# Expert stage: weights fetched by SyncE at a register's address, gathered rows used later, tile turned at quarter 0

### Which function is being tuned?

```python
def _moe(x, router_w, w1, b1, w2, b2, gamma, beta):
    logits = x_flat @ router_w                       # 8192 x 8
    gate_vals, gate_idx = jax.lax.top_k(logits, 2)
    gate_w = jax.nn.softmax(gate_vals, axis=-1)
    gates = zeros_like(logits).at[arange(N)[:, None], gate_idx].set(gate_w)
    h = gelu(einsum('nd,edf->enf', x_flat, w1) + b1[:, None, :])
    out = einsum('enf,efd->end', h, w2) + b2[:, None, :]
    res = x_flat[None, :, :] + out
    normed = (res - mean(res)) * rsqrt(var(res) + 1e-6)
    expert_out = normed * gamma[:, None, :] + beta[:, None, :]
    return einsum('end,ne->nd', expert_out, gates)

x = x + _layernorm(_moe(_layernorm(x), ...))
```

### What does the change do?

SP fetches each tile's two sets of weights with direct DMAs at an address that it loads into a register; the plan therefore leaves the tile's expert number instead of row numbers. SP's fetch for the tile three ahead stands behind the store of tile g - 2. PE turns tile g + 2 at quarter 0 instead of 2, ACT copies it at quarter 1 instead of 2 and makes the squares at quarter 2 instead of 1. A gathered chunk of batch 0 is weighed one tile later, mixed one later, and its reciprocal root, final normalisation and store come two, two and three tiles later. Routing uses three PSUM buffers instead of two, and the choice of the best two stands one chunk later on DVE.

```diff
+        def fetch_weights(g):
+            b, i = divmod(g, NT)
+            k = g % NW
+            if g >= NW:
+                sp.wait_ge(y_ready.sem, y_ready.at(0, g - NW + 1))
+                sp.sem_inc(sp_ticks.sem, 1)
+            if i == 0:
+                sp.wait_ge(slot_ready.sem, slot_ready.at(0, 2 * (b + 1)))
+                sp.sem_inc(sp_ticks.sem, 1)
+            e = nc.sync.value_load(wrow[0:1, b, i:i + 1], min_val=0, max_val=NE - 1)
+            sp.dma_start(w1s[:, k, :].bitcast(F32), w1tab[bass.ds(e * P, P), :]).then_inc(w_loaded[k].sem, 16)
+            sp.dma_start(wbuf[:, k, :], wtab[bass.ds(e * P, P), :]).then_inc(w_loaded[k].sem, 16)
...
+        for k in range(2):
+            sp.wait_ge(w_stored[k].sem, 2 * uses(2, k, NE))
+            sp.sem_inc(sp_ticks.sem, 1)
         for g in range(3):
+            fetch_weights(g)
             load_x(g)
         for g in range(ALL):
             if g + 3 < ALL:
                 load_x(g + 3)
             if g >= 2:
                 store_y(g - 2)
-            if g >= NT + 2 and g % NT - 2 in MIX_AT:
-                store(MIX_AT[g % NT - 2])
+            if g + 3 < ALL:
+                fetch_weights(g + 3)
+            if g >= NT and g % NT - 5 in MIX_AT:
+                store(MIX_AT[g % NT - 5])
...
-        def load_weights(g):
...
-            nc.gpsimd.indirect_dma_start(out=wbuf[:, k, :], out_offset=None, in_=wtab,
-                                         in_offset=bass.IndirectOffsetOnAxis(wrow[:, b, i:i + 1], 0)) \
-                .then_inc(w_loaded[k].sem, 16)
-            nc.gpsimd.indirect_dma_start(out=w1s[:, k, :].bitcast(F32), out_offset=None, in_=w1tab,
-                                         in_offset=bass.IndirectOffsetOnAxis(wrow[:, b, i:i + 1], 0)) \
-                .then_inc(w_loaded[k].sem, 16)
...
-        for g in range(4):
-            load_weights(g)
         for g in range(ALL):
...
-            if g >= 1 and g + 3 < ALL:
-                load_weights(g + 3)
             if g >= 1:
                 rstd_expert(g - 1)
-            if b == 1 and i - 1 in MIX_AT:
-                rstd_last(MIX_AT[i - 1])
+            if b == 1 and i - 3 in MIX_AT:
+                rstd_last(MIX_AT[i - 3])
...
             gelu(n)
-            if f == 1 and g >= 1:
+            if f == 1 and g + 2 < ALL:
+                take(g + 2)
+            if f == 2 and g >= 1:
                 squares(g - 1)
-            if f == 2 and g + 2 < ALL:
-                take(g + 2)
-            if f == 3 and b == 1 and i in MIX_AT:
-                weigh_first(MIX_AT[i])
+            if f == 3 and b == 1 and i - 1 in MIX_AT:
+                weigh_first(MIX_AT[i - 1])
...
-            nc.vector.tensor_scalar(owner[:, :], owner[:, :], float(NE - 1), float(P), ALU.min, ALU.mult) \
+            nc.vector.tensor_scalar(owner[:, :], owner[:, :], float(NE - 1), None, ALU.min) \
                 .then_inc(plan.sem, 1)
...
-            nc.vector.tensor_scalar(wrow[:, b, :], owner[:, :], iota_p, None, ALU.add).then_inc(slot_ready.sem, 1)
+            nc.vector.tensor_copy(wrow[:, b, :], owner[:, :]).then_inc(slot_ready.sem, 1)
...
-            for c in range(first, first + BC + 2):
+            for c in range(first, first + BC + 3):
...
-                if first <= c - 2 < first + BC:
-                    top2(c - 2)
+                if first <= c - 3 < first + BC:
+                    top2(c - 3)
...
-            if b == 1 and i - 1 in MIX_AT and g < ALL:
-                last_norm_due = MIX_AT[i - 1]
-                mix(last_norm_due)
             if b == 1 and i - 2 in MIX_AT and g < ALL:
-                last_norm(MIX_AT[i - 2])
+                mix(MIX_AT[i - 2])
+            if b == 1 and i - 4 in MIX_AT and g < ALL:
+                last_norm(MIX_AT[i - 4])
...
-                last = nc.tensor.matmul(Hb[:, c % 2, NE * t:NE * t + NE], xlnT[:, P * t:P * t + P], router[:, :],
+                last = nc.tensor.matmul(Hb[:, c % 3, NE * t:NE * t + NE], xlnT[:, P * t:P * t + P], router[:, :],
                                         start=True, stop=True)
...
             outputs(n)
-            if f == 2 and g + 2 < ALL:
+            if f == 0 and g + 2 < ALL:
                 turn_tile(g + 2)
```

More of the change, by code:

```diff
@@ L1521, in _ @@
         for c in range(BC):
-            if c not in [MIX_AT[i] for i in MIX_AT if i + 2 < NT]:
+            if c not in [MIX_AT[i] for i in MIX_AT if i + 5 < NT]:
                 store(c)
@@ L1645, in _ @@
         for c in range(BC):
-            if c not in [MIX_AT[i] for i in MIX_AT if i + 1 < NT]:
+            if c not in [MIX_AT[i] for i in MIX_AT if i + 3 < NT]:
                 rstd_last(c)
@@ L1714, in _ @@
             gelu(n)
-            if f == 1 and g >= 1:
+            if f == 1 and g + 2 < ALL:
+                take(g + 2)
+            if f == 2 and g >= 1:
                 squares(g - 1)
-            if f == 2 and g + 2 < ALL:
-                take(g + 2)
-            if f == 3 and b == 1 and i in MIX_AT:
-                weigh_first(MIX_AT[i])
+            if f == 3 and b == 1 and i - 1 in MIX_AT:
+                weigh_first(MIX_AT[i - 1])
         squares(ALL - 1)
+        for c in range(BC):
+            if c not in [MIX_AT[i] for i in MIX_AT if i + 1 < NT]:
+                weigh_first(c)
         for c in range(BC, NTC):
@@ L1747, in top2 @@
             dve.wait_ge(routed.sem, routed.at(0, c + 1))
-            logits = Hb[:, c % 2, 0:TT * NE].rearrange("p (t e) -> p t e", e=NE)
+            logits = Hb[:, c % 3, 0:TT * NE].rearrange("p (t e) -> p t e", e=NE)
             for t in range(TT):
@@ L1776, in route @@
             dve.wait_ge(plan.sem, plan.at(0, n + 4))
-            before = Hb[:, 2, 0:NE * BT].rearrange("p (e t) -> p e t", t=BT)
-            total = Hb[:, 2, NE * BT:2 * NE * BT].rearrange("p (e t) -> p e t", t=BT)
+            before = Hb[:, 3, 0:NE * BT].rearrange("p (e t) -> p e t", t=BT)
+            total = Hb[:, 3, NE * BT:2 * NE * BT].rearrange("p (e t) -> p e t", t=BT)
             flat = cum[:, :, :].rearrange("p e t -> p (e t)")
-            nc.vector.tensor_tensor_scan(flat, ones[:, :], Hb[:, 2, NE * BT:2 * NE * BT], 0.0, ALU.mult, ALU.add) \
+            nc.vector.tensor_tensor_scan(flat, ones[:, :], Hb[:, 3, NE * BT:2 * NE * BT], 0.0, ALU.mult, ALU.add) \
                 .then_inc(plan.sem, 1)
@@ L1933, in _ @@
                 low_x(g + 2)
-            if b == 1 and i - 1 in MIX_AT and g < ALL:
-                last_norm_due = MIX_AT[i - 1]
-                mix(last_norm_due)
             if b == 1 and i - 2 in MIX_AT and g < ALL:
-                last_norm(MIX_AT[i - 2])
+                mix(MIX_AT[i - 2])
+            if b == 1 and i - 4 in MIX_AT and g < ALL:
+                last_norm(MIX_AT[i - 4])
         scale(ALL - 1)
         for c in range(BC):
-            if c not in [MIX_AT[i] for i in MIX_AT if i + 1 < NT]:
+            if c not in [MIX_AT[i] for i in MIX_AT if i + 2 < NT]:
                 mix(c)
-            if c not in [MIX_AT[i] for i in MIX_AT if i + 2 < NT]:
+            if c not in [MIX_AT[i] for i in MIX_AT if i + 4 < NT]:
                 last_norm(c)
@@ L1962, in route @@
             pe.wait_ge(taken.sem, taken.at(0, c + 1))
-            pe.wait_ge(topi_ready.sem, topi_ready.at(0, TT * (c - 1)))
+            pe.wait_ge(topi_ready.sem, topi_ready.at(0, TT * (c - 2)))
             for t in range(TT):
-                last = nc.tensor.matmul(Hb[:, c % 2, NE * t:NE * t + NE], xlnT[:, P * t:P * t + P], router[:, :],
+                last = nc.tensor.matmul(Hb[:, c % 3, NE * t:NE * t + NE], xlnT[:, P * t:P * t + P], router[:, :],
                                         start=True, stop=True)
@@ L1971, in ranks @@
             picked = both[:, :, :].rearrange("p e t -> p (e t)")
-            nc.tensor.matmul(Hb[:, 2, 0:NE * BT], tri[:, :], picked, start=True, stop=True)
-            nc.tensor.matmul(Hb[:, 2, NE * BT:2 * NE * BT], ones[:, 0:P], picked, start=True, stop=True) \
+            nc.tensor.matmul(Hb[:, 3, 0:NE * BT], tri[:, :], picked, start=True, stop=True)
+            nc.tensor.matmul(Hb[:, 3, NE * BT:2 * NE * BT], ones[:, 0:P], picked, start=True, stop=True) \
                 .then_inc(ranks_mm.sem, 1)
```

### Where does the old version spend its time?

The page is one execution under the profiler, slowest core; times in us unless marked ns, Lnnn a source line. Parts: engine busy times, 40 slices in busy tenths (PEclk is TensorE's granted clock), DMA queues, the critical chain, the costliest instruction groups (busy, mean ns, idle before and its releaser), DMA issues. The chain is left out here.

```text
span 3120.4 us, 35526 instructions
## 1 busy us (share of the span) xinstructions
PE 2282.2 (73%) x8313; PEld 1090.4 (35%) x8313; DVE 2584.1 (83%) x3968; ACT 1540.8 (49%) x2698; POOL 2103.0 (67%) x1630
## 2 busy tenths in 40 slices
PE   4788777788888878787788787888874339886530
PEld 2233333333333333333333233333322238775530
DVE  3999999999999999999999999999994544444343
ACT  4556556555555565555556465556531015453320
POOL 2777768676767776777767676766662477755566
PEclk8989999888989998999889898989975559998875
DMA  6111111111111111111111111111113256664522
GB/s 207 48 28 27 28 39 43 34 29 34 41 41 34 34 27 35 34 38 31 42 34 34 35 39 43 28 34 28 34 27 95 86 198 191 206 216 128 156 76 64
DMA packets 123421, 204.92 MB, mean 66 GB/s; under 512 B 18188, under 2 KB 60424, under 8 KB 122888
## 3 DMA queue, kind: packets, MB, share of 16 engines
q1 hardware_dynamic: 104456, 128.39, 15.6%
q0 software_dynamic: 18496, 62.11, 6.5%
q10 hardware_dynamic: 256, 12.06, 1.2%
HBM read 98.67 MB, written 48.78 MB: 47 GB/s over the span
## 5 line engine op out<-in xcount | busy, mean ns | idle before, releaser
L488 POOL TENSOR_TENSOR hs<-hs,Crep 128x1024 f32<-128x1024 f32 x512 | 1239.9, 2423 | 349.3 <-DVE hs L946 328.2
L696 ACT ACTIVATE D<-D,negA 128x512 f32<-128x512 f32 x1024 | 673.8, 660 | 766.3 <-PE D L1161 751.3
L1171 PE MATMUL U<-stackU,sel 128*128 128x512 f32 x1024 | 639.4, 630 | 135.5 <-DVE dbx L931 116.0
L1161 PE MATMUL D<-stackD,sel 128*128 128x512 f32 x1024 | 508.1, 496 | 303.9 <-DVE hs L946 300.8
L931 DVE TENSOR_TENSOR dbx<-U,Brep 128x512 f32<-128x512 f32 x1024 | 679.2, 670 | 36.8 <-PE U L1171 36.5
L946 DVE TENSOR_TENSOR_SCAN hs<-D,carry,dbx 128x512 f32<-128x512 f32 x512 | 649.7, 1272 | 18.7 <-PE Y L1183 18.5
L946 DVE TENSOR_TENSOR_SCAN hs<-D,dbx 128x512 f32<-128x512 f32 x512 | 618.2, 1210 | 5.1 <-PE Y L1183 3.5
L1171 PEld LDWEIGHTS U<-stackU,sel 128*128 128x128 f32 x1024 | 208.3, 204 | 693.0 <-DVE dbx L931 467.9
L1161 PEld LDWEIGHTS D<-stackD,sel 128*128 128x128 f32 x1024 | 210.4, 205 | 627.8 <-DVE hs L946 583.4
L1183 PE MATMUL Y<-hs,red 128*32 128x512 f32 x2048 | 312.4, 682 | 3.7 <-POOL hs L488 3.7
L2004 PE MATMUL Ob<-wbuf,hT 128*128 128x128 f32 x1472 | 210.2, 288 | 85.8 <-ACT hT L1684 85.2
(11 more groups left out here) (204 smaller groups left out, 3277.5 us busy)
## 6 DMA issues: line engine op xcount, KB each, us to landing
stackD<-dhi SPq DMA_DIRECT2D x128, 128.0 KB, 2.3
stackD<-dlo SPq DMA_DIRECT2D x128, 128.0 KB, 2.4
stackU<-uhi SPq DMA_DIRECT2D x128, 128.0 KB, 2.3
stackU<-ulo SPq DMA_DIRECT2D x128, 128.0 KB, 2.4
xtile<-xg_scratch SPq DMA_DIRECT2D x46, 256.0 KB, 3.3
yg_scratch<-ytile SPq DMA_DIRECT2D x46, 256.0 KB, 2.3
xn<-in_L_attn_x SPq DMA_DIRECT2D x8, 512.0 KB, 3.9
x<-in_L_attn_x SPq DMA_DIRECT2D x8, 512.0 KB, 5.0
```

What stands on the lines that cost most here:

```text
L488: nc.gpsimd.tensor_tensor(h, h, Crep[:, u % 2:u % 2 + 1, :].to_broadcast([P, 2, CH]), ALU.mult) \
L696: nc.scalar.activation(D[:, k, :], D[:, k, :], ACT.Exp, scale=negA[:, at:at + 1]) \
L1161: nc.tensor.matmul(D[:, to, :], sel[:, k, :], stackD[:, q, :], start=True, stop=True) \
L1171: nc.tensor.matmul(U[:, s % 2, :], sel[:, k, :], stackU[:, q, :], start=True, stop=True) \
```

### What were the times without the change?

| what | value |
|---|---|
| median of 3 runs | 3123.96 us (3122.33 to 3124.57) |
| the profiled execution's own time | 3122.12 us |
| its span | 3120.4 us |
| PE busy in the span | 2282.2 us, 73% |
| DVE busy | 2584.1 us, 83% |
| ACT busy | 1540.8 us, 49% |
| POOL busy | 2103.0 us, 67% |
| mean granted clock of PE | 0.868 |

### What was expected?

PE's waits for weights, gathered rows, turned tiles and gelu were taken to hold the expert tiles at 9.5 us each. Saving 103 us there and 7 at the start, losing 3 in the tail, gave -107 us: 3017 us, between 2998 and 3052.

### Faster or slower?

Faster: a run takes 4.4% less time than it did.

The changed kernel takes 2983.26 us (median of 4 runs, 2981.87 to 2988.72) against 3123.14 us before: ratio 0.9556 (95% interval 0.954 to 0.9573), 140 us less. The profiled execution took 2984.40 us, its span is 2982.6 us.

The account below looks back on a forecast made before the run.

Parts of the forecast that it names:

- ACT's 148.2 us for gathered rows: Expert tiles' stretch before the change: ACT's total wait for gathered rows, one of three waits the change was to take on.
- 110.9 us for turned tiles: Same stretch: ACT's total wait for tiles turned by PE; turning at quarter 0 was to keep its copy from delaying a gelu.
- PE's 85.2 us: Same stretch: PE's total wait for ACT's gelu, the third wait the change was to take on.
- some 10 us of wait per chunk: Gathered output rows: using them one tile later by ACT and two by DVE exceeds this wait.
- a microsecond each: POOL's queue: claimed cost, with issue, of each of two weight gathers, which compete there with scatters and other gathers.
- A tile falls towards 7.06 us, I take 7.3: Expert tiles: 7.62 us falls towards PE's busy 7.06; 7.3 taken for weighing bursts and fuller DMA, 46 tiles 336 us, saving 103.
- 7 us more from fetching the first weights early: Ahead of the first tile: its weights can be fetched before the routing ends, saving 7 us more.
- 3 us lost in the tail: After the last tile: still bound by POOL's gathers, with two output chunks left over instead of one, 3 us lost.
- The rival, SP's queue going one by one at 13.2 us a tile: SP's in-order queue: weights, tile and store serial, 13.2 us a tile, kernel about 3290 us; slower was given 0.03.

### Why was the prediction wrong?

The prediction said: PE waits in the expert tiles, the change takes three of its waits away, a tile falls from a mean of 9.5 us to 7.3, the start gains 7 us and the tail loses 3, in sum 107 us. The kernel became 140 us faster. The direction was right, and so was the view that PE's waits in the tiles would go; but a tile was put too high, the gain at the start was put down to the wrong part, the routing counted for nothing, and the loss in the tail did not come. All four erred to the same side, and together they put the time below the range.

By the traces the span fell by 137.8 us. The tiles, from PE's first product to the end of its last, gave 122.2 us where 103 were forecast, the stretch ahead of them 13.5 where 7 were, and the stretch behind them gave 2.2 where 3 were to be lost. So 19 us of the miss lie in the tiles, 6.5 ahead of them and 5 behind them.

**The main cause.** An expert tile is now paced by PE alone: it takes 6.78 us, and PE is busy in all of them, where the 46 tiles took 9.5 us each before (436.9 us in all, now 314.7). Before, three lists that each run in order stood above that floor, in different tiles.
- POOL's list paced most of batch 0: three or four scatters, two gathers of weights and the root came to 8.0 or 9.2 us. With the weights put back on POOL alone the kernel took 3041.13 us, 58 us more.
- ACT's list stopped PE in batch 1, where a chunk's rows were weighed before they had landed. With the old place of the weighing and mixing alone put back it took 3037.51 us, 57 us more. Of the two parts that were put alone into the kernel before it was the larger: it saved 64 us, 62 of them in batch 1. The weights' move alone saved 32 us.
- The turn and ACT's copy at quarter 2 put that copy in front of a gelu and kept a tile at 7.62 us or more. With them and the old place of the squares put back the kernel took 3035.07 us, 53 us more.

With 16 us for the routing the four parts, each put back by itself, add up to 184 us, more than the 140 gained. That fits a tile that takes the longest of these lists and not their sum: as long as one is left, it hides a part of what the others gave. The weights' move shows it (32 us alone, 58 as the last part). The late use of gathered rows does not: 64 us alone and 57 as the last part are the same within the intervals. The turn and the routing were not tried alone. Cut at the reciprocal roots, 93.1 us of the gain lie in the tiles of batch 1, 30.8 us in those of batch 0 and 13.5 us ahead of the first root. Of the 93.1 us, 21.5 are PE's own busy time: the granted clock in batch 1 was 0.87 before and is 0.99 now, and a wait also costs PE some busy time, as the rows below show.

The prediction read the waits as ACT's 148.2 us for gathered rows, its 110.9 us for turned tiles and PE's 85.2 us. Of the first, 90.9 us lie after the last tile, where the change leaves them (92.9 after). The second did not fall but rose to 125.8 us, while PE's fell to 1.1: as long as ACT runs ahead of PE, it costs nothing. The prediction also had DVE use the gathered rows two tiles later, where the diff mixes them one tile later, and set this against some 10 us of wait per chunk. Within the tiles ACT had waited 57.3 us in 8 waits, and 2.1 us remained. POOL's own pace, 8.0 or 9.2 us a tile in most of batch 0, was not in the list, though the prediction named the two weight gathers ("a microsecond each", measured about 1.3 us). The sum did not suffer, since it took a target for a tile and not the sum of waits; that was luck.

**"A tile falls towards 7.06 us, I take 7.3": too high, and the largest miss.** From PE's first product (2550.5 us) to the end of its last (2862.73 + 2.46) the tiles took 314.7 us, 6.84 us each, not 336. That is 21 us; 2 of them are taken back, as the tiles before took 436.9 us (2563.96 to 2998.78 + 2.05) and not 439, since PE's last product ended 6.3 us before the last root and not 4. Two things were wrong. The 7.06 us of busy PE are no floor, since they hold what the wait itself costs the products around it. In the trace before, PE idles 0.56 us for a gelu in a tile; but from the start of the last product ahead of the wait to the start of the first product of the next group it takes 2743.62 - 2741.74 = 1.88 us, and without a wait, in the trace of after, 2703.26 - 2702.22 = 1.04 us. So an idle of 0.56 us costs 0.84 us, which is the whole of 7.62 - 6.78:

```profile
2741.74 0.40 PE L1994 MATMUL Hb<-xhi,w1s 128*128 128x512 f32 x1
...
2742.70 1.16 PE L2004 MATMUL Ob<-wbuf,hT 128*128 128x128 f32 x8 [0.56 <-ACT hT L1684]
...
2743.62 0.48 PE L1994 MATMUL Hb<-xhi,w1s 128*128 128x512 f32 x1
```

```profile
2702.22 0.39 PE L1991 MATMUL Hb<-xhi,w1s 128*128 128x512 f32 x1
...
2702.45 1.05 PE L2001 MATMUL Ob<-wbuf,hT 128*128 128x128 f32 x8
...
2703.26 0.48 PE L1991 MATMUL Hb<-xhi,w1s 128*128 128x512 f32 x1
```

The first three rows are the kernel before, the others the one after. By them the 0.28 us beyond the idle are, to 0.01 us, the 0.16 us by which the two groups overlap without a wait and the 0.11 us by which the eight products behind the wait take longer.

The other is the 0.24 us a tile that were added for ACT's bursts and a fuller DMA. In batch 0 PE has no idle at a DMA share of 0.74, and in batch 1, where ACT weighs the gathered chunks, it waits 1.1 us in all.

**"7 us more from fetching the first weights early": wrong cause.** 13.5 us were gained ahead of the first tile, but not by the weights. With the old routing put back and the weights still fetched by SP, the first root stood at 2579.43 us, where the kernel before had it (2579.42). From the end of the routing to the first root the five kernels with SP's fetch took 130.4 to 131.7 us and the three with POOL's gathers 128.6 to 129.7, so the early fetch gained nothing; that stretch is even 1 to 2 us longer with it. The first tile's weights are there early, but the first product then waits for the second turned tile instead: its load is issued only when the last scatter has landed and SP has issued the first tile's load and the second tile's weights, and it lands in 5.39 us, with the weights of the next tiles on their way. In the trace of after the chain runs so (start us, length us, what):

```profile
2538.13 4.09 DMA xg_scratch<-xln,slot
...
2544.33 5.39 DMA xtile<-xg_scratch
2549.76 1.12 PE Tx L1977 x4
2550.88 4.08 PE Hb L1991 x12
```

**The routing was left out of the sum.** The diff gave it a third buffer for the logits and moved the choice of the best two one chunk later. In batch 0 that took DVE's wait for PE out of most chunks, from one to the next 6.23 us before and 3.43 after. With the old routing put back the kernel took 2998.07 us, 16 us more by the ratios, and the first root came 13.5 us later. This is the whole gain ahead of the first tile. As 7 us were forecast there for another reason, the number was missed by only 6.5: that it came near was luck. The routing was in the diff, but the prediction put it at nothing without a reason.

**"3 us lost in the tail": none.** From the last root to the end it is 112.9 us, 113.3 before. POOL's gathers bound it in both, as was said; two chunks were left over instead of one, as was said too, but they did not lengthen it.

**The rival, SP's queue going one by one at 13.2 us a tile: did not come.** In the changed kernel its four transfers of a tile land in 3.8, 4.5, 2.8 and 2.4 us, 13.5 us in all, while a tile takes 6.78 us: DMAs that SP issues one behind the other overlap. The Trainium skill ("DMA: Bandwidth & Descriptors", the section on the anatomy of one DMA) has a DMA of POOL's path at about 2.0 us and its bytes over 436 GB/s, and puts most of the 2 us on completion; for 512 KB that is an estimate of 3.2 us. Here, issued by SP and with other transfers beside it, the median is 3.8 us, above the estimate. The profile's rows of DMA issues in the changed kernel (KB each, us from issue to landing):

```profile
w1s<-w1tab_scratch SPq DMA_DIRECT2D x46, 512.0 KB, 3.8
wbuf<-wtab_scratch SPq DMA_DIRECT2D x46, 450.0 KB, 4.5
...
xtile<-xg_scratch SPq DMA_DIRECT2D x46, 256.0 KB, 2.8
yg_scratch<-ytile SPq DMA_DIRECT2D x46, 256.0 KB, 2.4
```

**A second way in which the turn at quarter 2 costs time.** With it put back, batch 1 took 190.1 us with SP fetching the weights, and with the late use of gathered rows alone in the kernel before it took 185.7 us with POOL fetching them. A free POOL did not help there, because in both ACT's squares, at quarter 1 in front of a gelu, waited for DVE's residual behind the mixing of a gathered chunk: 45.3 and 44.9 us, and PE waited for gelu 23.0 and 22.7 us. In the changed kernel, with the squares at quarter 2, the wait for the residual is 7.0 us in batch 1. What stays open is how the 53 us divide between the turn and the squares, as no run moved one without the other, and where the 4.4 us between the two kernels come from.

### What carries over to other kernels?

Where several in-order lists stand above the floor of a stage, a tile can cost the longest of them and not their sum: count every list per tile and take the difference from the floor. A part can then be worth more as the last one than alone (58 and 32 us for the weights), but need not (57 and 64 us for the gathered rows). A small wait of PE that comes back in every tile should be priced from start to start of its products, not by its idle time, and a part of the diff that lies ahead of the stage needs its own rows before it is left out. If an indirect DMA only fetches a whole block whose place one number gives, a direct DMA at a register's address takes it off POOL's list; the Trainium skill ("Perfetto Trace Analysis", DMA Optimizations) says that it may help to balance DMAs over the engines that can issue them where making descriptors is the limit. Here the runs agree: POOL spent 2.5 us of every tile on two of them, and without them batch 0, with the turn at quarter 2, went from 180.0 to 167.8 us.

### What did the runs show of the hardware?

- Moving 128 rows by an indirect DMA costs POOL about 1.26 us (0.96 busy and 0.30 of issue), whether a row is 512 bytes (scatter) or 4 KB (weights); weights of the same size fetched by SP at an address in a register cost POOL nothing, and SP's two issues are 0.34 us each.
- A PE idle of 0.56 us between the first and the second products, at full clock, cost 0.84 us (1.88 us from start to start instead of 1.04): ahead of it 0.16 us of overlap are lost, and the eight products behind it take 1.16 us instead of 1.05.
- A PE idle of 4.18 us behind gathered rows was followed by products at a granted clock of 0.50: eight took 2.05 us instead of 1.05.
- The DMA engines took a load of 250 GB/s, 0.74 of their time, in batch 0 of the changed kernel with no idle of PE.
